# An output buffer for each chunk of the projected rows in a graph layer

### Which function is being tuned?

```python
up0, up1 = h0 @ W_up0, einsum('ncx,cd->ndx', h1, W_up1)      # projection of every node
tpw = mlp(edge_rbf)                                          # four factors per edge and channel
x0, x1 = up0[snd], up1[snd]                                  # gather the sender's projected rows
m0e = tpw[:, 0] * x0 * sh0 + tpw[:, 3] * (x1 . sh1) / sqrt(3)
m1e = tpw[:, 1] * x0 * sh1 + tpw[:, 2] * x1 * sh0
msg = segment_sum([m0e, m1e], rcv)                           # sum over each node's edges
# node part: linear maps, polynomial, batch statistics; then layernorm(x + result)
```

### Which lines change?

The buffer `up_sb[s]`, with `s = k % 2`, becomes `up_sb[k]`: one for each of the 13 chunks, of the chunk's size. The wait for the store of chunk k-2 goes. The PSUM banks stay at two sets, and so do the semaphores that the stores count up and SyncE waits on at the end of the block.

```diff
-            up_sb = [sb(f"up_sb{s}", [P, CH, 2, J, C]) for s in range(2)]
+            up_sb = [sb(f"up_sb{k}", [P, len(tiles), 2, J, C]) for k, tiles in enumerate(chunks)]
...
                 def project(k):
                     s = k % 2
-                    at_least(act, up_out[s], 16 * (k // 2))
                     for q, t in enumerate(chunks[k]):
                         act.wait_ge(up_done, t + 1)
-                        nc.scalar.activation(up_sb[s][:, q, :, :, :].rearrange("p h j c -> p j h c"),
+                        nc.scalar.activation(up_sb[k][:, q, :, :, :].rearrange("p h j c -> p j h c"),
                                              up_ps[s][q][:, :, :, :], ACT.Copy).then_inc(copied, 1)
                     act.wait_ge(copied, chunks[k].stop)
                     act.dma_start(
                         up_dram[2 * P * chunks[k].start:2 * P * chunks[k].stop, :].rearrange("(q p) f -> p q f", p=P),
-                        up_sb[s][:, 0:len(chunks[k]), :, :, :].rearrange("p q h j c -> p (q h) (j c)"),
+                        up_sb[k][:, :, :, :, :].rearrange("p q h j c -> p (q h) (j c)"),
                     ).then_inc(up_out[s], 16)
```

### Where does the old version spend its time?

One profiled execution on the slowest core, in us unless ns is written; L12 is line 12 of the kernel. 1 busy time (PEld: TensorE's weight loads), 2 busy tenths in 40 slices (PEclk: granted clock), 3 DMA queues, 4 the chain that ended last, 5 costly groups with the idle time before them and its releaser, 6 DMA issues.

```text
span 2108.4 us, 51954 instructions
## 1 busy us (share of the span) xinstructions
PE 1835.3 (87%) x18510; PEld 1018.7 (48%) x18510; DVE 1486.4 (70%) x3613; ACT 524.8 (25%) x1006; POOL 1511.3 (72%) x1598
## 2 busy tenths in 40 slices
PE   5798888888888888888889999999999999989964
PEld 5354444444444444444445555555555555545543
DVE  4477666666666666666667777777777777777758
ACT  2122222222222222222222222222222222222225
POOL 2777777777777777777777777777777777777712
PEclk8699999999999999999999999999999999999985
DMA  8344344444444434444344434444444444344403
GB/s 300 108 117 113 114 113 113 113 114 113 114 113 114 113 113 113 114 113 113 113 115 114 114 113 114 113 113 114 113 113 113 113 115 113 113 113 114 112 21 125
DMA packets 156591, 244.46 MB, mean 116 GB/s; under 512 B 85280, under 2 KB 98208, under 8 KB 156544
## 3 DMA queue, kind: packets, MB, share of 16 engines
q0 software_dynamic: 75024, 204.97, 33.8%
q1 hardware_dynamic: 74912, 32.36, 5.8%
q10 hardware_dynamic: 6608, 6.55, 0.9%
HBM read 230.64 MB, written 13.11 MB: 116 GB/s over the span
## 4 chain that ended last, share of the span: by engine, by line
POOL 65%; issue 24%; PE 4%; DVE 3%; ACT 1%; POOLq 1%; DMA 1%; SPq 0%; DVEq 0%; ACTq 0%
POOL near_X L477 65%; PE near_tpw_ps L516 1%; DMA near_X<-up_rows,idx 1%; PE near_hid_ps L498 1%; PE near_hid_ps L493 1%; PE near_sum_ps L540 1%; DVE fin_z L1467 1%; PE near_hid_ps L503 0%; DVE near_prod L671 0%; PE near_sum_ps L537 0%; DVE fin_bn L1479 0%; DVE fin_z L1465 0%; POOLq L92 0%; DVE fin_mv L1485 0%; PE near_sum_ps L551 0%
## 5 line engine op out<-in xcount | busy, mean ns | idle before, releaser
L477 POOL DMA_INDIRECT near_X<-up_rows,idx x1563 | 1481.0, 948 | 517.8 <-issue 513.3
L671 DVE TENSOR_TENSOR near_prod<-near_tpw_ps,near_X 128x384 f32<-128x384 f32 x1564 | 789.1, 545 | 0.0
L667 DVE TENSOR_TENSOR near_prod<-near_tpw_ps,near_X 128x256 f32<-128x256 f32 x782 | 324.3, 415 | 523.6 <-DMA near_X<-up_rows,idx 488.9
L604 ACT ACTIVATE near_hid<-near_hid_ps 128x512 f32<-128x512 f32 x588 | 351.3, 597 | 1083.7 <-PE near_hid_ps L503 565.3
L516 PE MATMUL near_tpw_ps<-table,near_hid 64*128 64x256 f32 x3136 | 451.7, 407 | 0.0
L537 PE MATMUL near_sum_ps<-near_prod,near_hot 128*24 128x256 f32 x3130 | 251.3, 392 | 193.5 <-DVE sums L681 193.5
L516 PEld LDWEIGHTS near_tpw_ps<-table,near_hid 64*128 64x128 f32 x3136 | 274.1, 189 | 196.1 <-issue 148.1
L540 PE MATMUL near_sum_ps<-near_prod,near_hot 128*24 128x128 f32 x9378 | 339.3, 277 | 0.0
L540 PEld LDWEIGHTS near_sum_ps<-near_prod,near_hot 128*24 128x24 f32 x9378 | 278.7, 105 | 70.0 <-issue 3.1
L537 PEld LDWEIGHTS near_sum_ps<-near_prod,near_hot 128*24 128x24 f32 x3130 | 60.6, 101 | 412.3 <-issue 400.8
L493 PE MATMUL near_hid_ps<-rbf,table 32*128 32x512 f32 x392 | 222.4, 647 | 14.6 <-issue 13.8
(11 more groups left out here) (128 smaller groups left out, 691.0 us busy)
## 6 DMA issues: line engine op xcount, KB each, us to landing
near_X<-up_rows,idx POOLq DMA_INDIRECT x1563
rbf<-rbf_in_dram SPq DMA_DIRECT2D x196, 64.0 KB
x<-x_cm_dram SPq DMA_DIRECT2D x12, 512.0 KB, 13.7
up_rows<-up_sb ACTq DMA_DIRECT2D x12, 512.0 KB, 3.8
out_dram<-fin_y SPq DMA_DIRECT2D x12, 512.0 KB, 2.9
idx<-src_idx_dram SPq DMA_DIRECT2D x196, 4.0 KB
sh<-sh_in_dram SPq DMA_DIRECT2D x196, 16.0 KB
table<-table_dram SPq DMA_DIRECT2D x1, 998.0 KB, 9.2
```

Of the source, the lines that this page charges most:

```text
L477: pool.indirect_dma_start(out=X[u][:, t, :], out_offset=None, in_=up_dram[:, :], in_offset=bass.IndirectOffsetOnAxis(ap=idx[u][:, t:t + 1] ...
L604: nc.scalar.activation(out[:, :], hid_ps[:, :], ACT.Silu).then_inc((act1, act2, act3)[layer], 1)
L667: nc.vector.tensor_tensor(prod[u % 2][:, t, 0::7, :], tpw_ps[b][:, 0:n, 0::3, :], X[u][:, t, 0:C].unsqueeze(2).to_broadcast([P, n, 2, C]), ...
L671: done = nc.vector.tensor_tensor(prod[u % 2][:, t, 1 + 3 * v:4 + 3 * v, :], tpw_ps[b][:, 0:n, 1 + v:2 + v, :].to_broadcast([P, n, 3, C]), ...
```

### What were the times without the change?

| What | Value |
|---|---|
| Median of 3 runs (range) | 2104.28 us (2103.87 to 2105.52) |
| Profiled execution: its own time / span in the trace | 2110.75 us / 2108.4 us |
| Busy share of the span: PE, DVE, ACT, POOL | 87%, 70%, 25%, 72% |
| Chain of waits that ended last: POOL, issue, PE | 65%, 24%, 4% |
| Gathers on POOL (L477): count, busy, mean | 1563, 1481.0 us, 948 ns |
| Mean granted clock of TensorE | 0.961 |

### What happened to the run time?

About level: a run takes 0.3% less time than it did.

| | Kernel before | After the change |
|---|---|---|
| Median of 13 runs each, side by side (us) | 2105.46 (2103.87 to 2107.27) | 2098.72 (2097.89 to 2100.25) |
| Ratio, 95% interval | | 0.997 (0.9963 to 0.9978) |
| Profiled execution: its own time / span (us) | 2110.75 / 2108.4 | 2099.76 / 2097.9 |
| First gather of the edge stage (us) | 54.17 | 47.15 |

The account below looks back on a forecast made before the run. The prediction took DMA transfers to bound the projection, which delays the edge stage: 7.8 us gained by packing, less about 1 us for the last chunk, some 7 us off 2104.3, gives 2097.3 us, range 2093.5 to 2101.5 us.

Parts of the forecast that it names:

- The waits of ScalarE for stores, 25.2 us, go: In the projection, ScalarE's ten waits for output buffers, 25.2 us, vanish with a buffer per chunk; transfers remain as the bound.
- Nothing can be gained in bytes in the first 33 us: Over the projection's first 33 us the DMA engines are nearly full, at nine tenths in most slices, leaving no gain.
- 11.4 us of work in the last 19.3 us can be packed: Projection from 33.0 to 52.3 us: DMA shares average about 0.6; packed, it ends near 44.5 us, gaining 7.8 us.
- About 1 us comes off: At the projection's end, the last chunk must be multiplied, copied, stored and landed alone, taking about 1 us off the gain.
- The edge stage moves forward whole: The first gather, at 54.17 us, waits for the projection; the 1563 back-to-back gathers move forward by what the projection saves.
- The rival, slower: Early stores delay loads of x and TensorE's clock falls before the edge stage; costing 3 us net gives 2107 us; slower 0.04.
- The middle way: In the projection, ScalarE stalls at issuing stores to a full queue, and little is saved; no separate chance given.
- The level: Whole kernel's time: about 7 us off a start of 2104.3 us, giving 2097.3 us.

### Why the prediction held, and where its steps were off

The main cause: before the change, ScalarE could have no more than two stores outstanding. After 33 us, when the loads had landed, the DMA engines were busy for only 0.63 and 0.61 of the time (their share in two stretches), with pauses between pairs of stores. With a buffer for each chunk they are busy without a gap until the transfers are done, the first gather of the edge stage starts 7.02 us earlier (47.15 for 54.17 us), and the kernel takes 6.74 us less (2098.72 for 2105.46 us). With the 13 buffers kept and the old wait put back, the kernel took 2105.73 us beside 2105.88 us for the kernel before, so the wait, and not the buffers, is the cause.

The path was forecast rightly: the transfers packed, their end earlier, the edge stage moved forward whole. That 7.0 us came out almost exactly is in part luck, as two sizes missed in opposite directions (the third and fourth points).

Point by point:

- *The waits of ScalarE for stores, 25.2 us, go, but the gain is not 25 us: the transfers remain as a bound.* Right, though the 25.2 us hold ten issues of 0.37 us by ScalarE itself, so 21.5 us were waits. They went, and ScalarE waited about 11 us for TensorE; another 9.7 us between its copies went to its own issues. In the changed kernel the last store is issued at 38.88 us and the engines stay full until 43.2 us. Where every store was issued twice, 6.55 MB more made the kernel 18.2 us slower, close to the 17.0 us that these bytes take at the 385 GB/s of the trace.
- *Nothing can be gained in bytes in the first 33 us.* Nearly right: the DMA share there is 0.98 before and after, but 360 GB/s went through for 353. So 3.93 MB were left at 33 us for 4.18 MB before; these 0.25 MB are 0.6 us at 385 GB/s.
- *11.4 us of work in the last 19.3 us can be packed, to an end near 44.5 us, a gain of 7.8 us.* Right in kind, off in size. The tenths of the row round down, and by the shares of the stretches the work was 12.4 us; yet the packed block ended sooner than forecast, near 43.2 us: packets overlap (the share from 33 us to there is 1.08), so the sum of their times is too long a measure. The 3.93 MB left take 10.2 us at 385 GB/s. Before the change the last bytes moved near 51.6 us, so the transfers end 8.4 us earlier.
- *About 1 us comes off, since the last chunk must be multiplied, copied, stored and landed alone.* The reason was wrong and the size too small. The last chunk is not alone: its store is issued 11 us earlier than before (38.88 for 49.87 us), stands behind other stores and lands 6.1 us after its issue, near 45.0 us. What comes off is the time from the last full slice to the landing: 1.8 us after the change, at a DMA share of 0.09, for 0.4 us before, so 1.4 us. What moves so slowly there is not shown. The 8.4 us less 1.4 us make the 7.0 us. That store was also forecast to be issued some 7 us earlier, or just to land earlier; the landing moved by 7 us, the issue by 11.
- *The edge stage moves forward whole.* Right. In five kernels the time less the start of the first gather is 2050.8 to 2052.1 us, while that start moves by 18 us.
- *The rival, slower: loads of x delayed, and a lower clock of TensorE after a longer pause.* Neither cost anything visible. The last load of x did land later, near 30.4 us for 29.3 us before, but the engines had stores to move meanwhile. TensorE pauses 17.7 us for 13.8 us ahead of the edge stage; the granted clock at its start is 0.50 in both, the lower of the two levels, 1.2 GHz.
- *The middle way: ScalarE stalls at issuing.* It does, in part: its 13 issues, added up from the timeline, take 11.8 us, for 4.9 us before. Little of the gain is lost by it, since the DMA engines stay full meanwhile (a share of 0.98 up to 33 us).
- *The level.* 2097.3 us was forecast from a start of 2104.28 us, the median of three runs; over 13 runs the kernel before takes 2105.46 us. Forecast were 7.0 us of gain, measured 6.74 us.

The spans of the two profiled executions would have given 10.5 us. Of this, 3.7 us lie in the gather loop (1956.3 us before, 1952.6 us after); the loop took 1953.2 us with the old wait in place as well, and 1952.2 to 1953.2 us in every trace but that of the kernel before, so that part is most likely a matter of that one execution.

Why two stores are too few can be read from the timeline before the change (start, duration, instruction, idle before):

```profile
40.08 0.37 ACTq L281 DMA_DIRECT2D up_rows<-up_sb  x1
...
43.09 1.09 ACT L278 ACTIVATE up_sb<-up_ps 128x512 f32<-128x512 f32 x2 [1.46 <-DMA up_rows<-up_sb]
44.20 0.37 ACTq L281 DMA_DIRECT2D up_rows<-up_sb  x1
```

A store lands 3.0 us after its issue begins (median of the seven of 512 KB issued after 33 us), its buffer is filled by two copies, together 1.09 us, and the next store from it is issued: a round of 44.20 - 40.08 = 4.12 us. A store of 512 KB takes 1.36 us at 385 GB/s, so two buffers give the DMA engines 2 x 1.36 = 2.72 us of work in a round: an estimated share of 0.66. Measured were 0.63 and 0.61; some rounds were longer, the one before this 5.92 us. About 1.3 us of a store is no transfer: the store issued at 40.08 us, when nothing else moved, has its first bytes near 41.0 us, 0.9 us later, and behind the last bytes of the stage, near 51.6 us, 0.4 us pass until the landing.

The Trainium skill, in "DMA: Bandwidth & Descriptors", section "Anatomy of one DMA — SWDGE (gpsimd) path", describes such a fixed part for the transfers of GpSimd and puts most of it down to the confirmation that the last byte has been written. The trace agrees that there is such a part also for stores issued by ScalarE, 1.3 us, but here more of it lies ahead of the first bytes (0.9 us) than behind the last (0.4 us).

### What carries over to other kernels?

A wait for a store in front of a buffer's reuse costs what the DMA engines idle because of it, not what the waiting engine shows: here 25.2 us of waits were worth 6.7 us, read from the DMA share in the stretch where the loads are over. Two output buffers are too few when landing and refill together (4.12 us here) take longer than the transfers of both buffers (2.72 us); four gave the gain within the measurement (2099.38 us) for less than a third of the space of 13. The gain reaches the end whole here, as the next stage starts with the last landing.

### What did the runs show of the hardware that was not expected?

The issue of a store by ScalarE can take far longer than its usual 0.37 us while the DMA engines are full and several stores are under way: 3.18 and 2.44 us after the change, and up to 5.30 us with every store issued twice. With four buffers the longest is 1.32 us. The engine stands still in that time, so a buffer more does not always free it; what the issue waits for is not shown by these runs.

The DMA engines move less when only the stores are left (about 385 GB/s) than with loads and stores mixed (about 410 GB/s), though they are as busy. With every store issued twice they moved 344 GB/s from 52 to 60.5 us, at a share of 1.04. A full share is thus no measure of the rate; what sets the rate these runs do not show. The stores write rows of 1 KB.
